# A pass over 375,000 edges, re-tiled: two edge sets stacked in the partitions, 6 low row bits, 19-bit words, words moved by TensorE

### Which function is being tuned?

```python
all_emb = concatenate([user_emb, item_emb])        # 37,500 nodes x 64
acc = e = all_emb
for _ in range(3):                                 # 375,000 edges (rows, cols, vals)
    e = segment_sum(vals[:, None] * e[cols], rows, num_segments=37500)
    acc = acc + e
light = acc / 4
user_lm = 0.1 * ((phi3 @ phi4) @ user_lm_T) + 0.9 * (phi2 @ user_lm_T)
y = 0.5 * sum(light[users] * light[12500 + items], 1) + sum(user_lm[users] * item_lm[items], 1)
```

### What was edited?

A unit is now 4,096 edges: two sets of 2,048, one spread over partitions 0 to 63 and one over 64 to 127, by the low 6 bits of the row. The high digit is larger, so a word holds 19 bits, in two parts (10 low, 9 high) that two accumulating matmuls put into one float32. A pass has 92 units in place of 184. ScalarE spreads 12 of 16 units and VectorE 4; GpSimd spreads none. The mask is 128x1024, float32. TensorE moves the two 16-bit halves of the masked words, for 16 units (65,536 edges), into one bank per half, which VectorE copies out once. The words and bit masks are int32, the edges' lists have 3,072 columns a partition in place of 2,944, edges lie in another order over the partitions, and the bit masks are loaded again in every pass. Two maps are in flight in place of four.

```diff
+LO = 64
+HALF_SETS = P // LO
-UNIT = RUNS * RUN
+UNIT = HALF_SETS * RUNS * RUN
-VECTOR_UNITS = (0, 3, 6, 9, 12)
-POOL_UNITS = (5, 13)
+BODY = BUFFERS * UNITS
+VECTOR_UNITS = (2, 6, 10, 14)
+AHEAD = 2
+BITS = 19
+LOW_BITS = 10
...
-                    spread_lows(level)
+                    take(pool, s_pass["pool"], 1)
...
-                for r in range(RUNS):
-                    last = pe.matmul(map_bank[i % MAP_BANKS][r * WORD_LANES:(r + 1) * WORD_LANES, :], table[:, :], spread[:, b, r, :],
-                                     start=True, stop=True, tile_position=(0, r * WORD_LANES))
+                for part in range(2):
+                    for r in range(RUNS):
+                        for half in range(HALF_SETS):
+                            own = slice(half * LO, (half + 1) * LO)
+                            last = pe.matmul(banks[i % AHEAD * HALF_SETS + half][r * WORD_LANES:(r + 1) * WORD_LANES, :], table[own, part, :],
+                                             spread[own, b, r, :], start=(part == 0), stop=(part == 1), tile_position=(half * LO, r * WORD_LANES))
...
-                for c in range(RUN // P):
-                    at = (u * (RUN // P) + c) * RUNS
-                    last = pe.matmul(word_bank[h % 2][:, at:at + RUNS], masked[:, i % 2, c * P:(c + 1) * P],
-                                     select[:, 0 if i in VECTOR_UNITS + POOL_UNITS else 1, :], start=True, stop=True)
+                for plane in range(2):
+                    for d in range(2):
+                        at = masked[:, (pair * 2 + d) % 4, :].bitcast(f16).rearrange("p (s x t) -> p s x t", s=HALF_SETS, t=2)
+                        for half in range(HALF_SETS):
+                            j = d * HALF_SETS + half
+                            last = pe.matmul(word_bank[plane][j * WORD_LANES:(j + 1) * WORD_LANES, :], select[:, pair, :], at[:, half, :, plane],
+                                             start=(pair == 0), stop=last_pair, tile_position=(0, j * WORD_LANES))
...
+                for i in range(n):
+                    take(pe, s_masked[i % 4], 1)
+                    if more or i + AHEAD < n:
+                        words_of_low((i + AHEAD) % BODY)
+                    if i % UNITS == UNITS - 1:
+                        pe.sem_inc(s_word_of_used[i // UNITS], 1)
+                    if i % 2:
+                        own_words(i // 2, i == n - 1)
...
-                dve.scalar_tensor_tensor(masked[:, i % 2, :], word_of[:, h, u * RUN:(u + 1) * RUN], digits[:, 0:1], map_bank[i % MAP_BANKS][:, :],
-                                         ALU.is_equal, ALU.mult).then_inc(s_masked[i % 2], 1)
-                return dve.tensor_copy(word[:, bass.ds(chunk * CHUNK_COLUMNS, CHUNK_COLUMNS)], word_bank[h % 2][:, 0:CHUNK_COLUMNS])
+                own = slice(i % AHEAD * HALF_SETS * RUN, (i % AHEAD + 1) * HALF_SETS * RUN)
+                dve.scalar_tensor_tensor(masked[:, i % 4, :], word_of[:, h, u * HALF_SETS * RUN:(u + 1) * HALF_SETS * RUN], digits[:, 0:1],
+                                         map_banks[:, own], ALU.is_equal, ALU.mult).then_inc(s_masked[i % 4], 1)
+            def keep_words(body):
+                dve.tensor_copy(word_planes[:, bass.ds(body * RUN, RUN), 0], word_bank[0])
+                settle(dve.tensor_copy(word_planes[:, bass.ds(body * RUN, RUN), 1], word_bank[1]))
```

More of the change, by code:

```diff
@@ L82, in rec_kernel @@
     ctx = ExitStack()
-    with ctx, nc.allow_low_precision(reason="words of 10 bits, their sums and differences are exact in float16 and int16"):
+    with ctx, nc.allow_low_precision(reason="the parts of a word, their sums and differences are exact in float16"):
         def sb(name, shape, dt=f32):
@@ L129, in rec_kernel @@
         temp2 = field(2).bitcast(i32)
-        in_list = carver(lists[:, 6 * W:9 * W])
-        low = in_list([P, BUFFERS, RUNS, UNITS * RUN], u8)
+        in_tail = carver(lists[:, 6 * W:9 * W])
+        low = in_tail([P, BUFFERS, UNITS * RUNS * RUN], u8)
         records = lists[:, 6 * W:9 * W].rearrange("p (w f) -> p w f", f=3)
-        word = sb("word", [P, W], i16)
-        bit_mask = sb("bit_mask", [P, W], i16)
+        in_front = carver(lists[:, 0:3 * W])
+        word_of = in_front([P, BUFFERS, UNITS * HALF_SETS * RUN], u8)
+        masked = in_front([P, 4, HALF_SETS * RUN])
+        bit_mask = field(3).bitcast(i32)
+        distance = [field(3).bitcast(i16)[:, n * W:(n + 1) * W] for n in range(2)]
+        hit = field(4).bitcast(i16)[:, 0:W]
+        word = sb("word", [P, W], i32)
+        word_planes = word[:, :].bitcast(f16).rearrange("p (w t) -> p w t", t=2)
+        raw_run = word[:, 0:FLAT]
         keys = sb("keys", [P, W])
@@ L282, in rec_kernel @@
         result = sb("result", [P, 1])
-        banks = [pb(f"bank{i}", [P, 512]) for i in range(8)]
-        map_bank = banks[0:MAP_BANKS]
+        map_banks = pb("map_bank", [P, 4 * RUN])
+        banks = [map_banks[:, i * RUN:(i + 1) * RUN] for i in range(4)] + [pb(f"bank{i}", [P, 512])[:, :] for i in range(4, 8)]
         word_bank = banks[5:7]
+        wide_bank = banks[5:7]
+        differ_bank = banks[3]
         near_bank = banks[5][:, P:3 * P]
@@ L363, in buffer_of @@
         def buffer_of(i):
[L365 to L368, removed]
+            if i in VECTOR_UNITS:
+                return VECTOR_UNITS.index(i) % 2
+            return sum(j not in VECTOR_UNITS for j in range(i)) % 3
         def take(engine, semaphore, n):
@@ L419, in _ @@
                         broadcast(chunk)
-                        if level < LAST and chunk % 4 == 3 and chunk // 4 < len(zeroings):
-                            at, n = zeroings[chunk // 4]
+                        if chunk == BUFFERS - 1:
+                            sp.dma_start(bit_mask, bits_dram).then_inc(s_reloaded, 16)
+                        if level < LAST and chunk % 2 and chunk // 2 < len(zeroings):
+                            at, n = zeroings[chunk // 2]
                             sp.dma_start(by_partition(weights[level])[:, at:at + n], zeros[:, 0:n]).then_inc(s_zeroed[level], 16)
-                    if level == 0:
-                        sp.wait_ge(s_bits, 18)
-                        sp.dma_start(bit_mask[:, :], bits_dram).then_inc(s_reloaded, 16)
                 take(sp, s_reload, 1)
@@ L459, in landed @@
                     pool.sem_inc(semaphore, 1)
[L461 to L475, removed]
             def gather(h, j, level):
@@ L594, in _ @@
                     pool.sem_inc(s_hop_done, 1)
-                spread_lows(LAST)
+                take(pool, s_pass["pool"], 1)
                 for level in (LAST, LAST + 1):
@@ L602, in _ @@
         def _(act):
-            for n, out_bytes, digits_of in ((1, low_out, temp), (2, word_out, raw_flat)):
+            for n, out_bytes, digits_of in ((1, low_out, temp[:, 0:FLAT]), (2, word_out, raw_run)):
                 act.wait_ge(s_digits, n)
@@ L667, in tell @@
                 act.sem_inc(s_low_here[h], 1)
-                if any(i // UNITS == h for i in POOL_UNITS):
-                    act.sem_inc(s_low_pool[h], 1)
             def make_steps(h, more=True):
                 if more:
-                    take(act, s_low[(h + 1) % BUFFERS], 16)
+                    take(act, s_low[(h + 1) % BUFFERS], 16 * HALF_SETS)
                     tell((h + 1) % BUFFERS)
@@ L720, in _ @@
                     take(act, s_pass["act"], 1)
-                    take(act, s_low[0], 16)
+                    take(act, s_low[0], 16 * HALF_SETS)
                     tell(0)
@@ new lines, in words_of_low, with own_words @@
+                last.then_inc(s_map[i % AHEAD], 1)
+            def own_words(pair, last_pair):
+                if pair == 0:
+                    take(pe, s_words_free, 1)
+                for plane in range(2):
+                    for d in range(2):
+                        at = masked[:, (pair * 2 + d) % 4, :].bitcast(f16).rearrange("p (s x t) -> p s x t", s=HALF_SETS, t=2)
+                        for half in range(HALF_SETS):
+                            j = d * HALF_SETS + half
+                            last = pe.matmul(word_bank[plane][j * WORD_LANES:(j + 1) * WORD_LANES, :], select[:, pair, :], at[:, half, :, plane],
+                                             start=(pair == 0), stop=last_pair, tile_position=(0, j * WORD_LANES))
+                last.then_inc(s_masked_used[pair % 2], 1)
@@ L804, in last_sum, with read_body @@
+            def read_body(n, more):
+                for i in range(n):
[6 more added lines that the diff above has]
+                        own_words(i // 2, i == n - 1)
             def last_sum(t):
@@ L854, in _ @@
                 for level in range(LEVELS):
+                    take(pe, s_wanted, 1)
+                    for odd in range(2):
+                        last = pe.matmul(wide_bank[odd][:, 0:BUCKETS], halved[:, odd, :], wanted[:, :], start=True, stop=True)
+                    last.then_inc(s_wide, 1)
                     take(pe, s_bitmap, 1)
```

(77 more changed lines are left out.)

170 lines of the change are left out of this document (82 added, 88 removed).

### What does the profiler show before the change?

How to read it: one execution, slowest core, us unless ns; L and a number is a source line. 1 busy time by engine, 2 the same in 40 slices (tenths; PEclk the granted TensorE clock), 3 DMA queues, 4 the chain that set the end, 5 groups by cost and what they waited for, 6 DMA issues and landing times. The chain is left out here.

```text
span 2481.6 us, 22676 instructions; the slowest of 8 cores (2238.1 to 2481.6 us)
## 1 busy us (share of the span) xinstructions
PE 672.6 (27%) x5472; PEld 327.8 (13%) x5472; DVE 1247.8 (50%) x1841; ACT 779.5 (31%) x904; POOL 1318.3 (53%) x972
## 2 busy tenths in 40 slices
PE   1355452325545123221454530110111110110111
PEld 0112120201212011111121210000000000000000
DVE  5599997249999851110899998109710000000000
ACT  4367670037767001000777630111111111111111
POOL 1244454544445556664545320668766666666664
PEclk9999999999999985555555555555555555555555
DMA  7588760267785001121766630110111111111110
GB/s 237 163 260 254 253 211 1 14 183 258 252 249 190 1 9 19 19 19 25 242 216 222 204 124 2 23 23 17 21 23 24 23 22 22 24 23 22 23 23 17
DMA packets 87809, 245.49 MB, mean 99 GB/s; under 512 B 36381, under 2 KB 36637, under 8 KB 66781
## 3 DMA queue, kind: packets, MB, share of 16 engines
q1 hardware_dynamic: 52205, 215.85, 27.5%
q0 software_dynamic: 35424, 28.53, 7.6%
q10 hardware_dynamic: 144, 0.75, 0.1%
HBM read 216.06 MB, written 28.97 MB: 99 GB/s over the span
## 5 line engine op out<-in xcount | busy, mean ns | idle before, releaser
L681 ACT ACTIVATE work<-lists,step_bias 128x2048 f16<-128x2048 uint8 x309 | 598.6, 1993 | 341.6 <-ACTq L373 340.7
L466 POOL TENSOR_SCALAR work<-lists,lane 128x2048 f16<-128x2048 uint8 x69 | 388.5, 5630 | 506.5 <-POOLq L373 506.5
L1023 DVE TENSOR_SCALAR work<-lists,lane 128x2048 f16<-128x2048 uint8 x174 | 463.6, 2666 | 18.0 <-DVEq L373 18.0
L535 POOL DMA_INDIRECT work<-emb,last_idx x312 | 314.5, 1008 | 288.7 <-POOLq L373 189.1
L1034 DVE SCALAR_TENSOR_TENSOR work<-work,digits,bank 128x512 f16<-128x512 uint8 x552 | 388.4, 737 | 21.6 <-DVEq L373 20.4
L537 POOL DMA_INDIRECT work<-weights,last_idx x312 | 311.9, 1000 | 95.1 <-issue 82.6
L808 PE MATMUL bank<-work 128*64 128x64 f32 x624 | 103.1, 321 | 891.1 <-issue 607.7
L660 ACT ACTIVATE work<-work,last_cvr 128x64 f32<-128x64 f32 x312 | 91.5, 340 | 768.2 <-ACTq L373 435.0
L1333 DVE TENSOR_TENSOR light<-light,bank 64x256 f32<-64x256 f32 x1 | 0.4, 411 | 575.1 <-DVEq L373 575.1
L800 PE MATMUL bank<-select,work 128*128 128x4 f16 x2208 | 140.6, 168 | 378.5 <-PEq L373 377.0
L788 PE MATMUL bank<-work,step_map 128*32 128x512 f16 x1236 | 191.0, 606 | 39.4 <-PEq L373 38.9
(11 more groups left out here) (239 smaller groups left out, 823.9 us busy)
## 6 DMA issues: line engine op xcount, KB each, us to landing
lists<-row_low_digits SPq DMA_DIRECT2D x138, 1024.0 KB, 6.6
work<-row_words SPq DMA_DIRECT2D x552, 64.0 KB, 3.7
weights<-zeros SPq DMA_DIRECT2D x18, 1024.0 KB, 7.1
work<-emb,last_idx POOLq DMA_INDIRECT x312
work<-weights,last_idx POOLq DMA_INDIRECT x312
edge_records<-lists SPq DMA_DIRECT2D x1, 4416.0 KB, 20.7
lists<-vals SPq DMA_DIRECT2D x2, 1472.0 KB, 16.6
lists<-rows_flat SPq DMA_DIRECT2D x1, 1472.0 KB, 6.7
```

The lines of the kernel that those rows point to most:

```text
L466: pool.tensor_scalar(onehot_pool[:, b, :, :], low[:, h, :, u * RUN:(u + 1) * RUN], lane[:, 0:1], None, ALU.is_equal).then_inc(s_onehot_poo ...
L535: pool.indirect_dma_start(last_source[:, t, j, :], None, emb, bass.IndirectOffsetOnAxis(last_col(t, j), 0)).then_inc(s_last_got[t], 16)
L681: act.activation(steps[:, b, :, :], low[:, h, :, u * RUN:(u + 1) * RUN], ACT.Sign, bias=step_bias[:, :]).then_inc(s_steps[b], 1)
L1023: dve.tensor_scalar(onehot[:, b, :, :], low[:, h, :, u * RUN:(u + 1) * RUN], lane[:, 0:1], None, ALU.is_equal).then_inc(s_onehot[b], 1)
```

### How fast was the old version?

| what | value |
|---|---|
| device time, median of 3 runs | 2536.23 us (2513.5 to 2539.88) |
| the profiled execution, slowest core (core 0) | span 2481.6 us |
| spans of the 8 cores in it | 2238.1 to 2481.6 us |
| busy over the span | PE 27%, PEld 13%, DVE 50%, ACT 31%, POOL 53% |
| window 200 to 400 us (first pass but for its start and end) | DVE 195.84 of 200 us, ACT 124.08, PE 96.97, POOL 90.71, granted clock 1.00, DMA share 0.65, 204 GB/s |
| window 1240 to 1450 us (third pass) | DVE 209.68 of 210 us, ACT 148.03, PE 107.50, POOL 92.56, granted clock 0.50, DMA share 0.65, 213 GB/s |
| window 1560 to 2480 us (last list) | POOL 615.67 of 920 us, DVE 124.26 |

### What happened to the run time?

The kernel now needs 10.8% less time.

The changed kernel takes 2251.79 us (median of 4, 2248.97 to 2261.96) against 2535.53 us for the kernel before (median of 4): ratio 0.8919, 95% interval 0.8827 to 0.9012, faster by 284 us. In the profiled execution core 7 is the slowest, with a span of 2248.9 us; the other cores lie between 1911.2 and 2233.2 us.

What follows compares the result with a forecast made beforehand. It took VectorE to bound each old pass at about 300 us, and the new pass as 190 us from engines waiting for each other; 330 us back less 40 us of costs took 2536 to 2246 us, predicted 2245, range 2150 to 2360.

Steps and rivals of the forecast that it cites:

- That VectorE bounds the old pass: Old passes: VectorE busy 195.84 of 200 us, its one-hots, masks and copies about 300 us a pass, all on the path.
- its one-hots (128x2048) of 2.67 us are a mixture: VectorE's one-hots: 1.28 us alone, 6.27 us meeting GpSimd's; after the change 23 at 1.28 us, 29 us a pass.
- The mask of twice the width at 1.27 us: VectorE's masks in the new pass: 0.737 us plus 512 further elements, 117 us for 92.
- TensorE at 1.9 us a unit, 171 us a pass: New pass: 2 x 0.62 us for a unit's map and 0.62 for moving its words, if half-height tiles run together.
- three engines that wait for each other, and so 190 us a pass: New pass: VectorE 155, ScalarE 138, TensorE 171 us, with only two maps in flight, taken as 190 us.
- the rival in which the two half-height tiles take turns: TensorE's map 2.5 us, 285 us a pass, 320 with waits, kernel about 2636 us; chance of slower 0.05.
- the sum: Whole kernel: 2536 us less 290 us, from 330 us given back by three passes and 40 us against, making 2246 us.
- the forecast of 330 us for three passes: The three passes together give back 3 x 110 us.
- 40 us for all that comes against it: Costs across the kernel: int32 words, 4% wider lists, longer setup, wide tables of each level, more indirect DMAs; 40 us.
- More indirect DMAs in the last list: Last list: some more indirect DMAs, a part of the 40 us of costs, with no size of its own.
- about 2 us a pair: Last list: 312 pairs of indirect DMAs of about 2 us each set the pace.

### Why was the prediction right, and which of its steps were not?

The forecast was 2245 us and the kernel took 2252 us. The main cause of the gain is that VectorE, which was busy for 98% of each old pass, is needed for about half as long: on core 7 its busy time fell from 283, 273 and 278 us in the three passes to 145, 145 and 144 us, and the passes shrank by 331.4 us together. Nearly all of it is in the one-hots, 463.6 us before and 88.4 after; the masks, half as many but each 1.7 times as long, fell only from 388.4 to 344.2 us.

**That VectorE bounds the old pass, and that its one-hots (128x2048) of 2.67 us are a mixture of 1.28 us alone and 6.3 us against GpSimd's: right, and shown alone.** The old kernel, with only GpSimd's two one-hots of 16 moved to VectorE, has every one-hot at 1.27 to 1.29 us and took 2398.5 us in place of 2527.1 us, although VectorE had 69 more of them to do. Of the 331.4 us of the passes, 137.5 are this. The other 193.9 are the rest of the re-tiling, above all the halved units, with ScalarE's larger share of the spreads; they were not tried apart. Putting useless one-hots of the same size on GpSimd in the new kernel brought single instructions of up to 6.1 us back, and 17 us in the third pass. By the page "SBUF — State Buffer" of the Trainium skill, section "Who interferes with whom", VectorE in its two-port modes and GpSimd contend for a shared pair of ports, and the one that comes second is blocked for the whole instruction of the first; the trace agrees, with a VectorE one-hot of 5.85 us that started 0.66 us behind a GpSimd one of 5.43 us. The old kernel's masks, which read one operand from PSUM, stay at 0.73 to 0.75 us beside the same GpSimd work and were not held up.

**The mask of twice the width at 1.27 us: right.** It measured 1278 ns.

**TensorE at 1.9 us a unit, 171 us a pass, as the longest of three engines that wait for each other, and so 190 us a pass: this step failed.** The forecast took 0.62 us, the time of the old map's four matmuls, for each of a map's two parts of eight half-height matmuls, and 0.62 again for moving a unit's words. All sixteen together take 0.62 us where the granted clock is 1.00 and 1.05 us where it is 0.50, the move 0.32 and 0.52 us a unit, and TensorE is busy for 98 to 110 us a pass. The old rows gave no hint of the faster time: the four took 0.62 us in stretches with a granted clock of 1.00 as well as in those with 0.50. By the page "TensorE: Matmul & The Clock Gate" of the Trainium skill, section "Part 3: Packing small matmuls — row/col tiling", matmuls on different tiles of the array run at the same time in both directions; this trace agrees, eight tiles with two matmuls each starting and ending within 0.62 us, where one matmul alone takes 0.39 (median). So the rival in which the two half-height tiles take turns, 2.5 us for a map and a slower kernel, fell for the same reason. Passes without the zeroing's traffic last 162 us, not 190.

**DMA traffic had no term in the sum, and it sets part of the new pass.** Besides the broadcasts, passes 1 and 2 each carry nine transfers of 1 MB that zero a table for later. The passes of the old kernel had room for it all, being 279 us or longer; with its one-hots moved they already show it, 246 and 241 us with zeroing and 227 without. In the new one, passes 1 and 2 took 181 and 177 us against 161.5 for the third, and with the zeroing moved behind the pass they took 162 and 166 us and the kernel 2220 us, 24 to 32 us less. With well over half of the third pass's bytes left out that pass fell to 154 us. A fourth buffer for ScalarE's spreads changed nothing, 161.8 us, and one more one-hot of 16 on VectorE added 3.4 us (1.9 on the mean of the cores) where 7 were to be expected from VectorE alone. So VectorE's 145 us are the larger part of the new pass, and the broadcasts, with the zeroing among them, come on top with 8 us in the third pass and 23 to 27 in the others.

The remaining 10 us of waits within the 154 were not isolated by a run, but the trace says where they lie: 7.6 of them in the 61 us of that pass in which the granted clock is 0.50. In the changed kernel's own third pass VectorE waits for 10.6 of 47.8 us at 0.50 and for 6.6 of 113.7 us at 1.00. At 0.50 a unit costs TensorE 1.05 us for its map and 0.52 for its move, 1.57 us, which is as much as VectorE's 144 us over 92 units. So the forecast's picture of engines of like length that wait for each other fits those stretches; that the clock causes the waits is argued and not shown.

That the forecast of 330 us for three passes hit the 331 measured is luck. It was the difference of 300 and 190 us a pass, and the passes measured 284 and 173 us on the mean: both ends were 16 to 17 us too high. The old pass was summed from VectorE's work as 300 us, where VectorE was busy for 278 us. The new one came from a slow TensorE, and would have been 27 us too high without the zeroing's traffic, which the sum did not have.

**40 us for all that comes against it: too small, and from other causes.** It was 59 us ahead of the last list. Each pass starts 11 us later behind its table, 34 us in all: 18.3 us from the first broadcast to the first mask in place of 8.2. The first unit is ScalarE's now, which waits for two chunks before its first spread and starts 14.8 us behind the first broadcast; it was VectorE's before, which started after 5.8 us. That was not in the forecast, and what giving the first unit back to VectorE would save was not tried. More indirect DMAs in the last list, which were in it, did not come: core 7, the slowest one, has 320 pairs in both kernels. Their pace was misread too: about 2 us a pair is GpSimd's busy time, and a pair took 2.55 to 3.04 us from start to start. The remaining 25 us are a longer setup (14 us) and list work, such as int32 words and 4% wider lists; how it divides was not tried. At the same rate of gathers the last list itself was 7.5 us longer.

### What carries over to other kernels?

A mean instruction time that hides two values is a lead of its own: here moving two instructions of 16 away from a shared resource gave 5% of the kernel, without the re-tiling. When the bounding engine's time in a loop is halved, cost the loop's DMA again at the new pace: traffic that had fitted beside a pass of 283 us cost up to 27 us beside one of 160, and issuing the part that nobody waits for behind the loop gave about 30 us back. The time to the first result counts once for each start of a loop: look at which engine has the first unit and what it waits for, here 10 us more at each of three starts. And a forecast that hits can be the difference of two ends that are off alike, so compare both ends with the trace.

### What did the runs show of the hardware that was not expected?

The last list's gathers run at two rates: 2.55 to 2.65 us a pair on one die and 2.88 to 3.06 on the other, in every profiled execution. It was cores 0 to 3 that were slow in the profile before and cores 4 to 7 in all others, the old tiling with GpSimd's one-hots moved to VectorE among them. For 320 pairs that is about 140 us, half of what this change gave; what makes a die slow was not found. A profile of one execution can name another slowest core than the timed ones have.

Broadcasts to 64 partitions move less for the same DMA share: the new third pass runs at 211 GB/s with a share of 0.93, the old third one, whose low bits go to all 128 partitions, at 205 GB/s with 0.63, and the third one of the old kernel with GpSimd's one-hots moved at 255 GB/s with 0.84. In these passes 512 KB of low bits to 64 partitions land 12.1 us after their issue (median), and 1,024 KB to 128 partitions after 6.4 and 5.8 us. A landing time holds the wait behind other transfers as well: the zeroing's transfers of 1,024 KB, the same in both kernels, went from 7.1 to 13.8 us. By the page "SBUF — State Buffer", section "Door 1: The DMA port swizzle", of the Trainium skill, partitions 0 to 63 lie on only eight of 16 ports. The lower rate agrees with it; no run here changed the partitions alone, so that cause is argued and not shown.
